# Two graph-attention layers on eight cores: new instruction orders, load order and PSUM banks, and the last softmax sums ahead of their values

## Chip, cores and metric

One Trainium2 chip, eight cores, one program on all of them. Each core takes four of the 32 graphs and all weights; the cores don't talk to each other. The metric is the device time of the slowest core in microseconds. Engines are named as the profile names them: PE (TensorE matmul) and PEld (its weight loads), DVE (VectorE), ACT (ScalarE), POOL (GpSimd), SP (the queue that issues all DMAs).

## The reference

Per graph: `x` is 256 nodes by 256 features, `adj` a 256 by 256 integer adjacency.

```python
h = relu(layernorm(x))                                   # layer 0
Wh = h @ W;  e = leaky(Wh@a1 [:,None] + Wh@a2 [None,:])  # slope 0.2
e = where(adj > 0, e, -9e15);  att = softmax(e, axis=1)
x = x + leaky(att @ Wh)
h = relu(layernorm(x))                                   # layer 1, 8 heads of 32
q, k, v = h @ Wq.T, h @ Wk.T, h @ Wv.T
c = softmax(where(adj != 0, q@k.T / sqrt(32), -inf)) @ v
gate = sigmoid(concat(c, h) @ Wg.T + bg)
x = x + gate * h + (1 - gate) * c
```

## The kernel before, in words

Nodes lie on 128 partitions in two tiles (T = 2), features in two halves (FT = 2). Every engine has one long list of steps, written out by hand at the end of its block; a step is a small function with arguments such as (half or head, graph, PSUM bank). There is no other scheduler: the order on an engine is that list, and the engines meet only at semaphores, on which each step waits for its inputs. So a step that waits holds everything behind it on its engine.

PSUM has eight banks of 128x512 f32. On PE, `take(k, step, *signal)` claims bank k, and first waits for the signal that frees what the bank held. The last arguments of PE's steps are banks.

The steps of one graph g, in the order of the data. **Layer 0:** `statistics(0,g)` and `normalise(0,g)` (DVE) make the centred, clipped input; `feature_transposes` (PE) and `features_out` (ACT or DVE) turn it; `products(t,g)` and `product_out` give WH; `sibling_rows`, `gat_leaky`, `gat_maxima` (with mask M0 of `gat_mask`), `column_exps`, `gat_inverse`, `gat_weights_norm` make the attention; `graph_sum` multiplies, `sum_leaky` takes it out, and `residual` adds it to X. **Layer 1:** `statistics(1,g)`, `inverse_std`, `normalise(1,g)`, `feature_transposes2`, `relu_high` and `relu_low` give h as a high and a low part; `qk_product(0 or 1,g)` and `values(g)` are each three products per pair, with weights that `weights(n)` splits in the same way (high part on ACT, low part on POOL or DVE). `scores(o,g)` computes four heads' scores into four banks, `score_max(u,g)` (DVE) adds mask MN (of `query_mask`) and takes each row's maximum, `max_parts`, `max_transposes` and `max_out` turn the maxima. `scores_t(o,g)` computes the scores again, transposed, with mask M1 (of `key_mask`), its copies MR on other partitions, and the maxima subtracted, all as products into the bank. `exps(u,g)` (ACT) takes the exponentials PT. `tile_sum(u,g)` (POOL or DVE) adds the two halves of PT into PA. `weighted(o,g)` multiplies PT with V into the left half of a bank and PA with ones, for the sums, into its right half, and signals both as one (`pv_mm`). `inverse_sum` (ACT) takes log and exponential of the sums; `attention_out` (DVE) multiplies, giving C. `gate_x` (from h, needs no C) and `gate_c` (from C) add up in the gate's bank; `gate_exp`, `gate_cut`, `gate_inverse` make the sigmoid G. `c_transposes` turns C, `difference` gives D = h - C and XC = X + C, `mix_product` D*G, `output` adds, `store` writes.

SP loads in a fixed order: for each graph x, adjt (the transposed adjacency) and adj, and the weights, each 256 KB. After the loads `spread_mask(g)` waits for M1 of graph g and issues the twelve copies to MR that `scores_t(o,g)` waits for. `keep_warm(n,k)` issues n products on PE that nobody reads. The core lines of the part that is changed beside the orders, on PE:

```python
                if added:
                    pe.wait_ge(p_add[FT * g + o], added)
                for t in range(T):
                    for r in range(HG):
                        if r >= added:
...
                last.then_inc(pv_mm, 1)
```

## Time and profile before

| | us |
|---|---|
| median of 3 runs | 110.75 (110.04 to 115.6) |
| the profiled execution: device time | 110.04 |
| its span, slowest core (core 4) | 108.2 |
| spans of the eight cores | 107.2 to 108.2 |
| PE / PEld busy | 96.7 (89%) / 71.1 (66%) |
| DVE / ACT / POOL busy | 73.2 (68%) / 62.5 (58%) / 47.2 (44%) |
| mean granted TensorE clock, core 4 | 0.993 |

The span is from the first to the last instruction of a core; 1.8 us of the device time lie around it. Matmuls are pipelined and their ends are modelled, so neighbouring ones overlap in the rows, and the step from one start to the next is what a matmul costs. The columns of the stretches are PE, PEld, DVE, ACT, POOL, then the granted clock, the DMA share and GB/s.

### The profile page before, as it was taken

To read this page: it belongs to the slowest core of one execution; us is meant where nothing else is said; L and a number is where in the kernel's file an instruction comes from. 1 tells how busy PE (TensorE), PEld (TensorE's weight loads), DVE (VectorE), ACT (ScalarE), POOL (GpSimd) and SP (SyncE) were. 2 spreads that over 40 slices of the span, in tenths; PEclk is the share of its full clock that TensorE was granted. 3 is DMA by queue.
4 is the path that set the end of the run, shared out by engine and by line. 5 is a ranking of instruction groups with operands and counts; after the bars stand their busy time and mean duration, and the time that the engine had idled before them with its cause. 6 is when DMAs were issued, how large, how long until landed. Compare 5 with 4: busy or idle time off the path is not lost.

```text
span 108.2 us, 2740 instructions; the slowest of 8 cores (107.2 to 108.2 us)
## 1 busy us (share of the span) xinstructions
PE 96.7 (89%) x989; PEld 71.1 (66%) x989; DVE 73.2 (68%) x275; ACT 62.5 (58%) x144; POOL 47.2 (44%) x55
## 2 busy tenths in 40 slices
PE   2999989983989999979999999999999999999900
PEld 1348757862978888657858787685867666577700
DVE  2558699979959975999968498390597115146761
ACT  4032999866697242498526536708379354785460
POOL 7006756999999620025300132505408370508400
PEclk9999999999999999999999999999999999999997
DMA  1899999412110000000111000111000300000222
GB/s 51 198 300 228 323 265 352 135 41 57 52 49 0 0 6 0 0 0 24 46 49 36 6 0 22 45 49 36 6 0 0 103 0 0 0 6 6 97 97 100
DMA packets 8464, 7.53 MB, mean 70 GB/s; under 512 B 1281, under 2 KB 8449, under 8 KB 8450
## 3 DMA queue, kind: packets, MB, share of 16 engines
q1 hardware_dynamic: 8450, 7.35, 23.6%
q8 instruction: 8, 0.13, 0.6%
q14 instruction: 6, 0.05, 0.2%
HBM read 4.72 MB, written 1.05 MB: 53 GB/s over the span
## 4 chain that ended last, share of the span: by engine, by line
PE 62%; DVE 17%; DMA 8%; ACT 4%; issue 3%; SPq 3%; DVEq 0%; ACTq 0%
DMA X<-in_x 8%; PE bank L252 8%; PE bank L295 7%; PE bank L283 6%; PE bank L145 6%; PE bank L147 6%; PE bank L146 6%; PE bank L339 5%; PE bank L208 3%; PE bank L305 3%; PE bank L278 3%; PE bank L275 3%; DVE E L472 2%; SPq L783 2%; DVE bst L447 2%
## 5 line engine op out<-in xcount | busy, mean ns | idle before, releaser
L755 POOL TENSOR_TENSOR PA<-PT 128x256 f32<-128x256 f32 x20 | 14.7, 747 | 34.5 <-ACT PT L661 34.4
L495 DVE CUSTOM_DVE_ANT_0 SM<-bank,MN 128x256 f32<-128x256 f32 x64 | 23.3, 419 | 8.1 <-PE bank L252 8.1
L661 ACT ACTIVATE PT<-bank 128x512 f32<-128x512 f32 x32 | 16.9, 600 | 8.3 <-PE bank L283 8.3
L734 POOL TENSOR_SCALAR M<-ADJT 128x512 bf16<-128x512 int32 x4 | 7.8, 1962 | 8.2 <-DMA ADJT<-in_adjt 8.1
L252 PE MATMUL bank<-KT,QT 32*128 32x256 f32 x128 | 9.1, 397 | 0.0
L295 PE MATMUL bank<-PT,V 128*32 128x256 f32 x128 | 8.6, 385 | 0.0
L283 PE MATMUL bank<-QT,KT 32*128 32x256 f32 x128 | 8.2, 374 | 0.0
L183 PE MATMUL bank<-w0s,HT 128*128 128x258 f32 (+1 forms) x32 | 8.1, 388 | 0.1
L447 DVE BATCH_NORM_STATS2 bst<-X 128x6 f32<-128x256 f32 x16 | 6.0, 415 | 3.2 <-DMA X<-in_x 3.2
L738 POOL TENSOR_SCALAR MN<-ADJ 128x512 bf16<-128x512 int32 x4 | 7.8, 1941 | 0.3
L339 PE MATMUL bank<-wgc,C 128*128 128x256 f32 x32 | 7.9, 389 | 0.0
L208 PE MATMUL bank<-WH,E 128*128 128x256 f32 x32 | 7.8, 386 | 0.0
L252 PEld LDWEIGHTS bank<-KT,QT 32*128 32x128 f32 x128 | 5.9, 184 | 2.1 <-issue 1.5
L513 DVE TENSOR_TENSOR PA<-PT 128x256 f32<-128x256 f32 x12 | 5.5, 470 | 2.6 <-ACT PT L661 2.5
L183 PEld LDWEIGHTS bank<-w0s,HT 128*128 128x128 f32 x32 | 5.8, 189 | 2.1 <-issue 1.2
L768 POOL TENSOR_TENSOR OUT<-D,XC 128x512 f32<-128x512 f32 x3 | 4.1, 1378 | 6.6 <-issue 4.5
L155 PE MATMUL bank<-identb 128*128 128x512 bf16 x12 | 5.0, 568 | 2.1 <-POOL identb L711 2.1
L339 PEld LDWEIGHTS bank<-wgc,C 128*128 128x128 f32 x32 | 5.8, 190 | 1.7 <-issue 1.1
L208 PEld LDWEIGHTS bank<-WH,E 128*128 128x128 f32 x32 | 5.7, 189 | 1.5 <-issue 0.8
L283 PEld LDWEIGHTS bank<-QT,KT 32*128 32x128 f32 x128 | 6.2, 184 | 0.7
L667 ACT ACTIVATE RI<-bank 128x256 f32<-128x256 f32 x8 | 3.1, 388 | 5.7 <-PE bank L305 5.7
L145 PE MATMUL bank<-H2h,wqh 128*128 128x256 f32 x16 | 4.8, 302 | 1.2 <-issue 1.2
(120 smaller groups left out, 248.4 us busy)
## 6 DMA issues: line engine op xcount, KB each, us to landing
MR<-M SPq DMA_DIRECT2D x48, 32.0 KB, 1.9
X<-in_x SPq DMA_DIRECT2D x4, 256.0 KB, 5.7
ADJT<-in_adjt SPq DMA_DIRECT2D x4, 256.0 KB, 7.6
ADJ<-in_adj SPq DMA_DIRECT2D x4, 256.0 KB, 7.3
out_dram<-OUT SPq DMA_DIRECT2D x3, 256.0 KB, 2.1
w0s<-in_w SPq DMA_DIRECT2D x1, 256.0 KB, 4.5
raw<-in_wq SPq DMA_DIRECT2D x1, 256.0 KB, 8.5
raw<-in_wk SPq DMA_DIRECT2D x1, 256.0 KB, 8.3
```

The costliest lines, as they stand in the source:

```text
L145: pe.matmul(ps, lh, rh, start=start and n == 0, stop=False)
L183: last = pe.matmul(ps[:, 0:n], HT[g % 2][:, f, t * P:(t + 1) * P], w0s[:, f, 0:n], start=(f == 0), stop=(f == FT - 1))
L208: last = pe.matmul(ps[:, t * F:(t + 1) * F], E0[g % 2][:, j, t * P:(t + 1) * P], WH[g % 2][:, j, 0:F], start=(j == 0), stop=(j == T - 1))
L252: last = pe.matmul(ps[r][:, t * N:(t + 1) * N], QT[g % 2][d, o, t * P:(t + 1) * P], KT[g % 2][d, o, :], start=True, stop=True)
L283: last = pe.matmul(ps[r][:, t * N:(t + 1) * N], KT[g % 2][d, o, t * P:(t + 1) * P], QT[g % 2][d, o, :], start=False, stop=(t == T - 1))
L295: pe.matmul(ps[r * DK:(r + 1) * DK, 0:N], V[g][:, t, o * P + r * DK:o * P + (r + 1) * DK], PT[HG * o + r][:, t, :], start=(t == 0), stop=( ...
L339: last = pe.matmul(ring["zt", g, t], C[g % 2][:, half, t * P:(t + 1) * P], wgc[:, half, :], start=False, stop=(half == FT - 1 and (t + 1) ...
L447: last = dve.bn_stats(bst[:, k, g, t, :], X[g][:, t, :])
L495: last = dve.tensor_tensor_reduce(out=SM[u][:, t, :], in0=ring["s", u, g][:, t * N:(t + 1) * N], in1=MN[g][:, t, :], scale=-1.0, scalar=BI ...
L661: act.activation(flat(PT[u][:, :, :]), ring["st", u, g][:, :], ACT.Exp, scale=SCALE).then_inc(p_exp, 1)
L734: pool.tensor_scalar(M0[g][:, :, :], ADJT[g][:, :, :], 0.0, NEG, ALU.is_le, ALU.mult).then_inc(m0_made[g], 1)
L755: pool.tensor_tensor(PA[u][:, :], PT[u][:, 0, :], PT[u][:, 1, :], ALU.add).then_inc(p_add[FT * g + u // HG], 1)
```

## The change

All five lists are rewritten: the orders on PE, DVE, ACT and POOL, the bank of nearly every PE step, and the order of SP's loads (`gat_mask`, `key_mask`, `query_mask` and others exist on both DVE and POOL, and change places). What each engine has more or less of: PE six `keep_warm` calls with 15 products for three with 12, the rest the same; DVE four `gat_mask`, two `query_mask` and one `key_mask` for four `key_mask`, 20 tile sums for 12, the outputs of graphs 0 and 2 added, one `mix_product` of a whole graph for two, `weights(2)` added, one `features_out` and one `gat_weights_norm` fewer; ACT one `features_out` and two `gat_weights_norm` more; POOL the other way round: 12 tile sums for 20, five masks for eight, three `weights` for four, one `gat_weights_norm` for two, two mixed products for one, one output for three.

The sums are taken out of `weighted` into a step of their own, `sums(o,g)`, that follows it; for the last four heads (o = 1, g = 3) it comes ahead of `weighted` and writes a bank of its own with a semaphore of its own, `sum_mm`. `difference` is cut in two: D stays, and XC is made by `carry`. `gate_c` is given an argument that no call uses. At the end of PE's list `gate_c(3,.)` now stands ahead of `c_transposes(3)`. On DVE the first steps, up to `normalise(0, 1)`, are as before.

```diff
-            def weighted(o, g, k, added=0):
+            def weighted(o, g, k):
 
                 if o == 0:
                     pe.wait_ge(v_out, g + 1)
@@ -292,18 +293,21 @@
                 ps = take(k, ("pv", o, g), c_out, FT * g + o + 1)
                 for t in range(T):
                     for r in range(HG):
-                        pe.matmul(ps[r * DK:(r + 1) * DK, 0:N], V[g][:, t, o * P + r * DK:o * P + (r + 1) * DK],
-                                  PT[HG * o + r][:, t, :], start=(t == 0), stop=(t == T - 1))
-                if added:
-                    pe.wait_ge(p_add[FT * g + o], added)
-                for t in range(T):
-                    for r in range(HG):
-                        if r >= added:
-                            last = pe.matmul(ps[r * DK:(r + 1) * DK, N:2 * N], ones[:, :], PT[HG * o + r][:, t, :],
-                                             start=(t == 0), stop=(t == T - 1))
-                        elif t == T - 1:
-                            last = pe.matmul(ps[r * DK:(r + 1) * DK, N:2 * N], ones[:, :], PA[HG * o + r][:, :], start=True, stop=True)
-                last.then_inc(pv_mm, 1)
+                        last = pe.matmul(ps[r * DK:(r + 1) * DK, 0:N], V[g][:, t, o * P + r * DK:o * P + (r + 1) * DK],
+                                         PT[HG * o + r][:, t, :], start=(t == 0), stop=(t == T - 1))
+                if LAST_FIRST and (o, g) == (FT - 1, GRAPHS - 1):
+                    last.then_inc(pv_mm, 1)
+
+            def sums(o, g, k=None):
+
+                pe.wait_ge(p_add[FT * g + o], HG)
+                if k is None:
+                    ps = ring["pv", o, g]
+                else:
+                    ps = take(k, ("sum", o, g), r_log, FT * g + o + 1)
+                for r in range(HG):
+                    last = pe.matmul(ps[r * DK:(r + 1) * DK, N:2 * N], ones[:, :], PA[HG * o + r][:, :], start=True, stop=True)
+                last.then_inc(pv_mm if k is None else sum_mm, 1)
...
+            keep_warm(10, 0); feature_transposes(0, 0); vector_rows(1); products(0, 0, 2); products(1, 0, 3)
+            first_columns(); feature_transposes(1, 4); sibling_rows(0, 5); products(0, 1, 6); feature_transposes(2, 7)
+            products(1, 1, 0); keep_warm(1, 1); products(0, 2, 1); sibling_rows(1, 2); keep_warm(1, 3)
+            graph_sum(0, 3); feature_transposes(3, 4); products(1, 2, 5); products(0, 3, 6); products(1, 3, 7)
+            keep_warm(1, 0); sibling_rows(2, 0); feature_transposes2(0, 2); graph_sum(1, 3); qk_product(0, 0, 4)
+            qk_product(1, 0, 1); values(0, 5); scores(0, 0, 2, 0, 3, 6); sibling_rows(3, 7); feature_transposes2(1, 1)
+            graph_sum(2, 4); scores(1, 0, 2, 7, 0, 5); values(1, 1); qk_product(0, 1, 3); qk_product(1, 1, 4)
+            max_transposes(0, 6); keep_warm(1, 2); bias_rows(2); scores_t(0, 0, 7, 0, 5, 3); feature_transposes2(2, 6)
+            graph_sum(3, 1); scores_t(1, 0, 7, 2, 0, 5); scores(0, 1, 3, 6, 4, 1); qk_product(1, 2, 7)
+            qk_product(0, 2, 2); feature_transposes2(3, 3); scores(1, 1, 0, 6, 5, 7); weighted(0, 0, 4); sums(0, 0)
+            weighted(1, 0, 2); sums(1, 0); scores(0, 2, 1, 0, 6, 5); values(2, 3); max_transposes(1, 7); values(3, 1)
+            scores_t(0, 1, 0, 3, 6, 7); scores(1, 2, 5, 4, 2, 1); qk_product(1, 3, 0); scores_t(1, 1, 3, 6, 5, 7)
+            qk_product(0, 3, 4); gate_x(0, 3); scores(0, 3, 6, 5, 2, 4); weighted(0, 1, 0); sums(0, 1)
+            max_transposes(2, 1); gate_c(0); scores_t(0, 2, 6, 5, 1, 2); scores(1, 3, 0, 7, 4, 3); weighted(1, 1, 6)
+            sums(1, 1); scores_t(1, 2, 5, 1, 0, 2); weighted(0, 2, 7); sums(0, 2); gate_x(1, 4); max_transposes(3, 3)
+            gate_c(1); c_transposes(0, 6); scores_t(0, 3, 5, 1, 0, 3); weighted(1, 2, 2); sums(1, 2)
+            scores_t(1, 3, 4, 7, 5, 1); c_transposes(1, 0); gate_x(2, 3); gate_c(2); c_transposes(2, 4)
+            weighted(0, 3, 6); sums(0, 3); sums(1, 3, 7); weighted(1, 3, 2); gate_x(3, 5, 1); gate_c(3, 0)
+            gate_c(3, 1); c_transposes(3, 3); keep_warm(1, 0)
...
 
             def attention_out(o, g):
                 dve.wait_ge(r_inv, FT * g + o + 1)
+                if LAST_FIRST and (o, g) == (FT - 1, GRAPHS - 1):
+                    dve.wait_ge(pv_mm, FT * GRAPHS)
...
+            def carry(g):
+
+                dve.wait_ge(c_t, g + 1)
+                if g >= 2:
+                    dve.wait_ge(fin[g - 2], T)
+                ps = ring["c", g][:, :]
                 dve.tensor_tensor(flat(XC[g % 2][:, :, :]), ps, flat(X[g][:, :, :]), ALU.add).then_inc(xc_made, 1)
...
+            statistics(0, 2); normalise(0, 2); gat_mask(0); gat_maxima(0); features_out(2); gat_inverse(0)
+            gat_weights_norm(0); statistics(0, 3); normalise(0, 3); gat_mask(1); gat_maxima(1); residual(0)
+            statistics(1, 0); gat_inverse(1); normalise(1, 0); query_mask(0); gat_mask(3); relu_low(0); gat_mask(2)
+            gat_maxima(2); residual(1); weights(2); statistics(1, 1); gat_inverse(2); normalise(1, 1); score_max(0, 0)
+            score_max(1, 0); gat_maxima(3); relu_low(1); score_max(2, 0); score_max(3, 0); gat_inverse(3)
+            score_max(4, 0); score_max(5, 0); score_max(6, 0); score_max(7, 0); max_parts(0); query_mask(1)
+            statistics(1, 2); normalise(1, 2); gate_bias(); relu_low(2); residual(3); statistics(1, 3)
+            score_max(0, 1); score_max(1, 1); normalise(1, 3); score_max(2, 1); score_max(3, 1); tile_sum(7, 0)
+            score_max(4, 1); score_max(5, 1); score_max(6, 1); relu_low(3); score_max(7, 1); max_parts(1)
+            score_max(0, 2); score_max(1, 2); score_max(2, 2); score_max(3, 2); attention_out(0, 0)
+            attention_out(1, 0); score_max(4, 2); score_max(5, 2); tile_sum(4, 1); score_max(6, 2); tile_sum(0, 1)
+            tile_sum(1, 1); score_max(7, 2); tile_sum(3, 1); tile_sum(5, 1); max_parts(2); score_max(0, 3)
+            tile_sum(6, 1); score_max(1, 3); score_max(2, 3); attention_out(0, 1); score_max(3, 3); key_mask(3)
+            tile_sum(7, 1); score_max(4, 3); score_max(5, 3); score_max(6, 3); tile_sum(0, 2); score_max(7, 3)
+            max_parts(3); gate_cut(0); attention_out(1, 1); tile_sum(6, 2); tile_sum(7, 2); tile_sum(5, 2)
+            attention_out(0, 2); difference(0); tile_sum(4, 2); tile_sum(3, 3); gate_cut(1); tile_sum(1, 3)
+            tile_sum(0, 3); carry(0); attention_out(1, 2); difference(1); tile_sum(4, 3); tile_sum(2, 3)
+            mix_product(1); tile_sum(6, 3); output(0); tile_sum(7, 3); gate_cut(2); carry(1); attention_out(0, 3)
+            difference(2); carry(2); attention_out(1, 3); output(2); gate_cut(3, 0); gate_cut(3, 1); difference(3)
+            carry(3); mix_product(3, 0); mix_product(3, 1); output(3, 0); output(3, 1)
...
             def inverse_sum(o, g):
-                act.wait_ge(pv_mm, FT * g + o + 1)
+                own = LAST_FIRST and (o, g) == (FT - 1, GRAPHS - 1)
+                if own:
+                    act.wait_ge(sum_mm, 1)
+                else:
+                    act.wait_ge(pv_mm, FT * g + o + 1)
                 if g:
                     act.wait_ge(c_out, FT * (g - 1) + o + 1)
-                act.activation(RI[:, o, :], ring["pv", o, g][:, N:2 * N], ACT.Ln).then_inc(r_log, 1)
+                act.activation(RI[:, o, :], ring["sum" if own else "pv", o, g][:, N:2 * N], ACT.Ln).then_inc(r_log, 1)
...
+            features_out(0); inverse_std(0, 0); weights(1); product_out(0, 0); product_out(1, 0); features_out(1)
+            gat_leaky(0); inverse_std(0, 1); product_out(0, 1); column_exps(0); product_out(1, 1); inverse_std(0, 2)
+            gat_leaky(1); weights(0); sum_leaky(0); features_out(3); column_exps(1); product_out(0, 2)
+            inverse_std(1, 0); product_out(1, 2); gat_weights_norm(1); inverse_std(0, 3); relu_high(0); weights(2)
+            gat_leaky(2); sum_leaky(1); product_out(0, 3); column_exps(2); product_out(1, 3); qk_out(1, 0)
+            qk_out(0, 0); inverse_std(1, 1); gat_leaky(3); relu_high(1); value_out(0); column_exps(3); sum_leaky(2)
+            qk_out(0, 1); max_out(0); inverse_std(1, 2); gat_weights_norm(3); value_out(1); exps(0, 0); exps(1, 0)
+            exps(2, 0); relu_high(2); exps(3, 0); qk_out(1, 1); sum_leaky(3); exps(4, 0); exps(5, 0)
+            inverse_std(1, 3); exps(6, 0); exps(7, 0); qk_out(1, 2); qk_out(0, 2); relu_high(3); weights(3)
+            inverse_sum(0, 0); inverse_sum(1, 0); value_out(2); max_out(1); value_out(3); exps(0, 1); exps(1, 1)
+            exps(2, 1); exps(3, 1); exps(4, 1); exps(5, 1); exps(6, 1); qk_out(0, 3); qk_out(1, 3); inverse_sum(0, 1)
+            max_out(2); exps(7, 1); gate_exp(0); exps(0, 2); exps(1, 2); exps(2, 2); exps(3, 2); inverse_sum(1, 1)
+            gate_inverse(0); exps(4, 2); inverse_sum(0, 2); exps(5, 2); exps(6, 2); max_out(3); exps(7, 2)
+            gate_exp(1); exps(0, 3); exps(1, 3); exps(2, 3); exps(3, 3); inverse_sum(1, 2); exps(4, 3); exps(5, 3)
+            exps(6, 3); exps(7, 3); gate_inverse(1); gate_exp(2); inverse_sum(0, 3); gate_inverse(2)
+            inverse_sum(1, 3); gate_exp(3, 0); gate_exp(3, 1); gate_inverse(3, 0); gate_inverse(3, 1)
...
+            zeros(); weights(0); weights(1); key_mask(0); gat_weights_norm(2); residual(2); query_mask(2)
+            tile_sum(2, 0); key_mask(1); tile_sum(1, 0); key_mask(2); tile_sum(0, 0); tile_sum(3, 0); tile_sum(6, 0)
+            tile_sum(5, 0); tile_sum(4, 0); query_mask(3); weights(3); tile_sum(2, 1); tile_sum(1, 2); tile_sum(2, 2)
+            tile_sum(3, 2); tile_sum(5, 3); mix_product(0); mix_product(2); output(1)
...
+            load_graph(0, "x"); load_graph(1, "x"); load_a0(); load_w0(); load_weights(1); load_graph(2, "x")
+            load_graph(0, "adjt"); load_graph(3, "x"); load_graph(1, "adj"); load_weights(0); load_graph(1, "adjt")
+            load_graph(3, "adj"); load_graph(2, "adjt"); load_graph(0, "adj"); load_graph(3, "adjt"); load_weights(4)
+            load_weights(3); load_bias(); load_weights(2); load_graph(2, "adj"); spread_mask(0); spread_mask(1)
+            spread_mask(2); spread_mask(3); store(0); store(1); store(2); store(3, 0); store(3, 1)
```

## Rows read from the trace of the kernel before

**Rows 1.** The chain that ended last, by engine.

```profile
PE 62%; DVE 17%; DMA 8%; ACT 4%; issue 3%; SPq 3%; DVEq 0%; ACTq 0%
```

**Rows 2.** Busy time by stretch: us, then each engine's busy time (x instructions).

```profile
5.90:31.40 25.50, 22.44 (x122) 17.44 (x122) 21.51 (x68) 18.30 (x49) 19.05 (x13) 1.00 0.64 183
31.40:102.60 71.20, 70.53 (x861) 52.44 (x860) 46.87 (x191) 40.50 (x87) 25.76 (x29) 1.00 0.08 21
102.60:108.20 5.60, 0.00 (x0) 0.00 (x0) 2.34 (x7) 1.94 (x5) 0.35 (x1) 0.85 0.27 95
```

**Rows 3.** Who waited for whom, PE, 31.4 to 102.7 us.

```profile
PE bank L217 <- DVE XN L465: 0.4, 1, 0.4
PE bank L275 <- ACT PT L661: 0.3, 1, 0.3
```

**Rows 4.** Instructions in order of time: start us, us; the last is the chain's.

```profile
20.73 0.68 DVE L482 TENSOR_TENSOR X<-X,HR 128x512 f32<-128x512 f32 x1
...
23.53 1.41 DVE L465 TENSOR_SCALAR XN<-X,mv,rstd 128x256 f32<-128x256 f32 x2 [0.60 <-ACT rstd L594]
...
25.00 0.66 PE L217 MATMUL bank<-ident,XN 128*128 128x128 f32 x4 [1.04 <-DVE XN L465]
...
32.77 1.07 PE bank L252 x16
```

**Rows 5.** The first nine idle products on TensorE, in order of time.

```profile
2.14 4.02 PE L155 MATMUL bank<-identb 128*128 128x512 bf16 x9 [2.14 <-POOL identb L711]
```

**Rows 6.** Groups of instructions by line and form: busy us, mean ns.

```profile
L755 POOL TENSOR_TENSOR PA<-PT 128x256 f32<-128x256 f32 x20 | 14.7, 747 | 34.5 <-ACT PT L661 34.4
L734 POOL TENSOR_SCALAR M<-ADJT 128x512 bf16<-128x512 int32 x4 | 7.8, 1962 | 8.2 <-DMA ADJT<-in_adjt 8.1
L513 DVE TENSOR_TENSOR PA<-PT 128x256 f32<-128x256 f32 x12 | 5.5, 470 | 2.6 <-ACT PT L661 2.5
L417 DVE TENSOR_SCALAR M<-ADJT 128x512 bf16<-128x512 int32 x4 | 2.6, 662 | 0.0
L422 DVE TENSOR_SCALAR WH<-WH,ri 128x256 f32<-128x256 f32 x4 | 1.6, 447 | 0.1
L541 DVE TENSOR_TENSOR D<-D,G 128x512 f32<-128x512 f32 x2 | 1.4, 692 | 0.9 <-ACT G L683 0.9
```

**Rows 7.** Pieces of the chain, 74 to 94 us: start us, us.

```profile
74.81 1.08 PE bank L252 x16
...
82.69 0.23 PE bank L324
84.28 0.36 PE bank L275 x16
...
85.94 0.43 PE bank L324
...
87.75 1.00 PE bank L295 x16
...
89.18 0.59 PE bank L349 x4
...
91.43 1.92 PE bank L339 x8
```

**Rows 8.** The twelve mask copies of the last graph on the DMA queue.

```profile
65.75 8.05 SPq L806 DMA_DIRECT2D MR<-M  x12
```

**Rows 9.** The end, in order of time.

```profile
99.52 0.42 DVE L520 TENSOR_TENSOR C<-bank,RI 128x256 f32<-128x256 f32 x1 [0.70 <-ACT RI L669]
...
100.69 1.89 PE L339 MATMUL bank<-wgc,C 128*128 128x256 f32 x8
...
105.36 0.42 DVE L548 TENSOR_TENSOR OUT<-D,XC 128x256 f32<-128x256 f32 x1
```

**Rows 10.** A masked minimum (ns min/median/max), and the GpSimd instruction beside its longest.

```profile
L472 DVE CUSTOM_DVE_ANT_0 E<-E,M x8: 393/412/1536, 13.5 to 33.5; 128x256 f32<-128x256 f32 x8
...
28.16 1.29 POOL L729 TENSOR_TENSOR wgl<-raw,wgh 128x512 fp32r<-128x512 f32 x1
```

More of the change, by code:

```diff
@@ L330, in gate_x, with gate_c @@
                 ring["zn", g] = n
-            def gate_c(g, f=None):
+            def gate_c(g, f=None, tile=None):
                 for half in range(FT) if f is None else (f,):
@@ L337, in gate_c @@
                         pe.wait_ge(w_in[4], 16)
-                    for t in range(T):
+                    for t in range(T) if tile is None else (tile,):
                         last = pe.matmul(ring["zt", g, t], C[g % 2][:, half, t * P:(t + 1) * P], wgc[:, half, :],
@@ L358, in _ @@
-            qk_product(0, 0, 7); sibling_rows(3, 3); qk_product(1, 0, 5); feature_transposes2(1, 1); values(0, 2)
-            scores(0, 0, 4, 6, 0, 7); qk_product(0, 1, 5); scores(1, 0, 1, 3, 2, 4); qk_product(1, 1, 6)
-            values(1, 5); scores(0, 1, 0, 7, 1, 6); graph_sum(2, 3); max_transposes(0, 5); graph_sum(3, 2)
-            scores_t(0, 0, 4, 0, 3, 5); feature_transposes2(2, 7); scores_t(1, 0, 2, 4, 1, 0)
-            scores(1, 1, 6, 3, 5, 7); qk_product(0, 2, 2); qk_product(1, 2, 4); weighted(0, 0, 6, added=4)
@@ L363, in _ @@
-            scores(0, 2, 1, 0, 2, 3); weighted(1, 0, 4, added=4); feature_transposes2(3, 5); max_transposes(1, 7)
-            values(2, 1); scores_t(0, 1, 6, 0, 4, 7); scores(1, 2, 2, 1, 3, 5); c_transposes(0, 6)
-            qk_product(0, 3, 0); scores_t(1, 1, 2, 4, 7, 1); qk_product(1, 3, 3); weighted(0, 1, 5, added=4)
-            scores(0, 3, 0, 2, 6, 4); max_transposes(2, 3); gate_x(0, 7); scores_t(0, 2, 1, 3, 0, 5)
-            weighted(1, 1, 2, added=4); scores(1, 3, 6, 1, 4, 3); gate_c(0); values(3, 0)
@@ L368, in _ @@
-            scores_t(1, 2, 5, 6, 7, 1); weighted(0, 2, 4, added=4); max_transposes(3, 3); gate_x(1, 0)
-            scores_t(0, 3, 5, 6, 7, 3); gate_x(2, 2); weighted(1, 2, 1, added=4); c_transposes(1, 5)
-            scores_t(1, 3, 6, 7, 4, 3); gate_c(1); weighted(0, 3, 6, added=4); gate_c(2); c_transposes(2, 5)
-            weighted(1, 3, 1, added=4); gate_x(3, 7, 4); c_transposes(3, 3); gate_c(3, 0); gate_c(3, 1)
+            keep_warm(10, 0); feature_transposes(0, 0); vector_rows(1); products(0, 0, 2); products(1, 0, 3)
@@ L550, in _ @@
             selections(); statistics(0, 0); normalise(0, 0); statistics(0, 1); gat_vectors(); normalise(0, 1)
-            key_mask(0); statistics(0, 2); statistics(0, 3); gat_maxima(0); normalise(0, 2); normalise(0, 3)
-            features_out(2); gat_inverse(0); gat_weights_norm(0); gat_maxima(1); key_mask(1); features_out(3)
-            key_mask(2); gat_inverse(1); gat_weights_norm(1); residual(0); key_mask(3); statistics(1, 0)
-            normalise(1, 0); gate_bias(); relu_low(0); statistics(1, 1); gat_maxima(2); normalise(1, 1)
@@ L683, in gate_inverse @@
                 act.activation(v, v, ACT.Exp, scale=-1.0).then_inc(g_made, step(t))
-            inverse_std(0, 0); features_out(0); inverse_std(0, 1); product_out(0, 0); product_out(1, 0)
-            features_out(1); gat_leaky(0); inverse_std(0, 2); product_out(0, 1); inverse_std(0, 3)
-            product_out(1, 1); column_exps(0); gat_leaky(1); weights(0); column_exps(1); sum_leaky(0); weights(1)
-            weights(2); weights(3); inverse_std(1, 0); sum_leaky(1); product_out(0, 2); product_out(1, 2)
```

49 lines of the change are left out of this document (2 added, 47 removed).

## The prediction

> **What bounds the kernel now.** I read the chain by engine first: 62% of the span is PE, 17% DVE [rows 1]. Then the stretches. From 31.4 to 102.6 us PE is busy for 70.53 of 71.20 us, while DVE has 46.87, ACT 40.50 and POOL 25.76 [rows 2]; PE waits there only twice, 0.4 and 0.3 us [rows 3]. So for 71 us the kernel is a row of matmuls without holes, and the other four engines only have to keep up. Two parts are not like that. In the **head**, 5.9 to 31.4 us, PE is busy for 22.44 of 25.50 us, some of it with products that nobody reads, and DVE for 21.51 us [rows 2]: layer 0 and the second layer norm go back and forth between PE, DVE and ACT, and PE waits for the normalised X of graph 0 (1.04 us) [rows 4]. In the **tail**, the last 5.6 us, PE does nothing [rows 2].
>
> From this follows the frame of the sum. The change takes no product away and adds three idle ones. So PE's work after the head stays, and the time moves only by (a) how early the head lets PE start its long row, (b) waits that come into the row, (c) the tail.
>
> **The head.** I walked the new lists of the five engines side by side, each step with the duration of its kind before. Only the result at the points that matter stands here.
> - The first call of `keep_warm` has ten products for nine. Nine took 4.02 us, so 0.45 us each [rows 5]; the first transposes go 0.4 us later, and with them `gat_vectors` on DVE. It is absorbed: the new order has x of graph 1 ahead of the weights of layer 0 and only then waits for other things.
> - `graph_sum(0)` comes at the same time as before (17.2 us): what it waits for is `gat_weights_norm(0)` on DVE, which has the same steps in front of it but for x of graph 3 (moved behind) and `gat_mask(0)` (moved in front, 0.66 us [rows 6]).
> - From there the new order is more direct. The residual of graph 0 started at 20.73 us [rows 4]; a DVE mask and a copy stood ahead of it. Now it can start at 19.85. The second normalisation of graph 0 ended at 24.94 us [rows 4]. Now the two steps of ACT that give its factor stand behind `features_out(3)`, `column_exps(1)` and a product copy, so only about 1.0 us is left of the lead: 23.9 us. By this I take it as slow as before (1.41 us for two instructions [rows 4]); with both at the mean of unhindered ones it would be 23.3.
> - Behind it on PE stand the transposes (0.66 us), the wait for h's low part, hidden by `graph_sum(1)` (1.93), two q and k products (1.42 each) and the values (1.42). The transposes, with a sibling row ahead, end at 24.85. 24.85 + 1.93 + 2.84 + 1.42 = 31.0 us for the first scores, against 32.77 [rows 4]. ACT comes out at the same time with q and k (30.7), so it is no earlier.
> - But before, by 32.77 us, PE had also done the sibling rows of graph 3 and the transposes of graph 1, 0.3 + 0.6 us, which now come later. Head: 32.77 - 31.0 - 0.9 = **0.85 us gained**.
>
> **DVE takes over work from POOL.** Per instruction: tile sum 747 ns on POOL, 470 on DVE; mask 1962 and 662 [rows 6]. DVE gets 8 x 0.47 (tile sums) + 3 x 0.66 (masks) + 0.69 (one whole-graph elementwise step, net of five) - 2 x 0.45 (one `gat_weights_norm` fewer) = **5.5 us more**, 73.2 to 78.7 us or 73% of the span. POOL loses about 16 us. Neither is on the path while PE's row has no holes: cover is the 24 us by which DVE is idle from 31.4 to 102.6 us [rows 2]. If that cover is used up somewhere, each us of DVE's lateness beyond the local reserve is one on PE.
>
> **Reserves in the long row.** By the walk no PE step waits, but several come close. (1) `scores(0,1)` takes the bank of `graph_sum(3)`, freed 0.3 us ahead. (2) `sums(1,3)` now stands ahead of the last product: DVE's last tile sum stands behind `mix_product(1)` and `output(0)` and ends 0.8 us ahead. (3) On ACT `gate_inverse(0)` waits for `gate_cut(0)`, which stands behind `max_parts(3)` on DVE, and four exponentials of graph 2 stand behind it; they end 0.6 us before `weighted(1,2)`. (4) `key_mask(1)` on POOL stands behind a tile sum of graph 0; its copies land 3.5 us ahead of `scores_t(0,1)`. (5) `key_mask(3)` on DVE now stands behind `attention_out(0,1)`, which waits for `weighted(0,1)`. From the end of that to `scores_t(0,3)` PE has, at their prices [rows 7]: gate_c 1.92 twice, scores_t 1.66 (84.28 to 85.94) twice, weighted with sums 1.43 (87.75 to 89.18) twice, scores 1.08, gate_x 1.6, transposes 0.59, and 0.4 for maxima: 13.7 us. In that time: inverse sum 0.85, C 0.4 and a maximum 0.7 with their waits 2.3 in all, the mask 0.45, twelve copies to issue 8.05 [rows 8], and 1.9 us until the last has landed (the median from issue to landing on the page): 12.7. Reserve 1.0 us.
>
> The waits of before in the row (0.3 us at the scores of graph 0 [rows 3]) go; one idle product (0.2 us) stands in the row. Stretch: 0, from -0.3 to what the rivals say.
>
> **The sums ahead of the last product.** Where before the sums ended, C of the last heads was ready at 99.94 us, and `gate_c` with it not before 100.69 [rows 9], since `gate_x(3)` filled the time: PE didn't wait for the sums. The new order shortens the path sums, log, exponential, C by the 1.0 us of the product [rows 7], but nobody waits for that path, so I cost it at nothing; without `gate_x` as a cover it would be worth up to 1.0 us. It adds a wait ahead of `weighted(1,3)`, reserve (2).
>
> **The tail.** Before: last gate product at 102.58, last output of DVE at 105.78, end 108.2 [rows 9]; 5.6 us. Now the last work of PE is the transposes of C, 0.6 us behind the gate. Two paths: gate, as before, -0.6 + 3.2 + 2.4 = 5.0 us from PE's end; transposes, D, XC, two mixed products, two outputs on DVE, 0.1 + 0.6 + 0.6 + 0.7 + 0.9 = 2.9, + 2.4 = 5.3. The longer sets it: **0.3 us gained**, at most 0.6, and nothing if ACT's gates for graph 2 push those for graph 3.
>
> **Sum.** 108.2 - 0.85 - 0.3 + 0.2 = 107.25 us of span; with the 1.84 around it, 109.1. Against the profiled execution's 110.04 it is -0.9%, against the median of three (110.75) -1.5%. The median after may lie a little above its fastest run, as before; I say **109.2 us**. A measurement of this kernel can tell about 2% from no change.
>
> **Rivals.**
> - *Slower: the copies of mask 3 come late.* Place: reserve (5). For it: 5.5 us more on DVE, and DVE has instructions that last far longer than their kind: 1536 ns against a median of 412, beside a GpSimd instruction that ends with it [rows 10]. Against it: DVE was idle for a third of the row. It decides from 1.0 us of lateness at `key_mask(3)`; if none of the 5.5 us is hidden ahead of it, PE stands for 4.5 us: 109.1 + 4.5 = **113.6**. From 2 us of lateness the kernel is no better than before. Chance 0.14.
> - *The reserves break one by one.* (1) to (3) are each under 0.8 us, and the walk has no slack for latencies; two of them broken by some 0.7 us: 109.1 + 1.4 = **110.5**, no change. Chance 0.2.
> - *Faster: the head gains in full.* The long instructions on DVE up to 33 us come to 1.12 [rows 10] + 0.75 in the normalisation [rows 4], and others like them. If they go because POOL is idle from 24.5 to 29.5 us in the new lists, the second normalisation ends at 23.3 or earlier and the chain behind it is PE's alone: 0.6 us, and as much again for graph 1 and in `gat_weights_norm(0)`: 109.1 - 1.6 = **107.5**. Chance 0.2.
> - *The sums do something after all*, as PE's end comes earlier than DVE's and ACT's queues: 0 to 1.0 us, inside the ranges above.
>
> That DVE and POOL hold each other up is a rule too: the Trainium skill, Advanced Engine Details and Errata, section VectorE Performance Modes, says that the second SBUF port of VectorE is shared with GpSimd, so that two-port instructions and GpSimd's block each other. The pair in [rows 10] looks like this. By that rule the move of work from POOL to DVE would pay twice, and 107.5 would be the time.
>
> **Chances and range.** Forecast (108.3 to 110.0) 0.46; reserves 0.2; late copies 0.14; full head 0.2. Leaving out the worst of the late copies and the best of the full head gives 107.2 to 112.0. Faster by over 2% (under 108.5) is the full head and a sliver of the forecast: 0.24. Slower by over 2% (over 113.0) is the upper half of the late copies and accidents: 0.1. Within: 0.66.
>
> **What would show it.** Right: first scores on PE near 31 us; PE busy over 98% from there to the end; DVE's share near 73%; transposes of C as PE's last work before an idle product, some 5.3 us before the end. Wrong: PE waiting for DMA or SP's copies at `scores_t(0,3)`, or for tile sums at `sums(1,3)`; first scores before 30 us (full head) or after 32; a tail that is as long as before because ACT, not DVE, ends it.

## The result and the profile after

| | before | after |
|---|---|---|
| device time | 110.04 to 111.67 us (5 runs) | median 108.7 us, 108.13 to 109.31 (12 runs) |
| ratio after/before | | 0.981, 95% interval 0.976 to 0.987 |
| profiled execution | 110.04 us, span 108.2 | 109.31 us, span 107.3 |
| spans of its cores | 107.2 to 108.2 us, mean 107.7 | 104.6 to 107.3 us, mean 105.95 |

Seven of the twelve runs of the kernel before that were taken beside it were in a slower state of the chip (115.05 to 115.92 us); such runs are left out here and below. The changed kernel is 1.9% faster. The forecast was 109.2 us, 1.4% under the 110.75 it was set against: the sign is right and the time lies in the range. The forecast ratio, 0.986, still lies inside the interval of the measured one, so the total alone doesn't show that the gain is larger than forecast; the parts below do.

The changed kernel's page, with the columns of before; the stretches of its slowest core, core 2, answer to [rows 2]:
```profile
PE 96.4 (90%) x992; PEld 71.9 (67%) x992; DVE 77.1 (72%) x285; ACT 63.8 (59%) x149; POOL 32.1 (30%) x41
...
PE 56%; DVE 19%; ACT 10%; DMA 6%; issue 3%; SPq 1%; POOL 1%; DVEq 0%; POOLq 0%; ACTq 0%
```
```profile
5.90:31.40 25.50, 23.13 (x127) 18.43 (x127) 17.86 (x63) 19.00 (x53) 6.81 (x6) 0.93 0.55 163
31.40:102.00 70.60, 69.52 (x859) 52.15 (x859) 54.40 (x207) 42.54 (x94) 23.25 (x22) 1.00 0.10 27
102.00:107.30 5.30, 0.00 (x0) 0.00 (x0) 2.24 (x6) 1.01 (x3) 0.00 (x0) 0.69 0.36 126
```
DVE's 77.1 us (72%) are near the forecast 78.7 (73%), POOL's are down to 32.1. PE's long row is as full as before, and the tail has no PE. But this core is not like the other seven: its clock was low early on. The reader should look at all cores before reading one:
```profile
core 1: 104.6 us, clock 0.997
core 2: 107.3 us, clock 0.969
...
core 4: 106.2 us, clock 0.977
...
```
So I cut each core's span at the same five steps and took the mean of eight cores (own sums from the timelines, minimum and maximum in brackets):

| from ... to | before | after |
|---|---|---|
| span's start to first layer-0 product | 7.83 | 7.88 |
| ... to `graph_sum(0)` | 9.11 (8.74-9.93) | 8.05 (7.84-9.52); 7.84 on seven cores |
| ... to second-norm transposes of graph 0 | 7.32 (7.08-7.67) | 6.95 |
| ... to first scores | 7.47 | 6.54 |
| ... to the last gate product's end | 69.96 | 69.56 |
| ... to the span's end | 6.00 (5.62-6.37) | 6.97 (6.38-7.62) |

The head gives 2.36 us, the long row 0.40, and the tail takes 0.97 back: -1.74 us with the 0.05 at the start. Of the head's gain, 0.93 (7.47 to 6.54) is work that was only put off, as forecast.

**Head.** DVE of core 4 from 9.8 us, first of before, then of after. Columns: start, duration, engine, line, operation, idle time before with its releaser. The third fence is PE of after.
```profile
9.89 0.61 DVE L461 TENSOR_SCALAR XN<-X,mv 128x256 f32<-128x256 f32 x2
10.42 0.42 DVE L417 TENSOR_SCALAR M<-ADJT 128x512 bf16<-128x512 int32 x1
...
12.55 0.75 DVE L447 BATCH_NORM_STATS2 bst<-X 128x6 f32<-128x256 f32 x2 [0.77 <-DMA X<-in_x]
...
13.51 0.39 DVE L472 CUSTOM_DVE_ANT_0 E<-E,M 128x256 f32<-128x256 f32 x1
...
14.17 1.49 DVE L461 TENSOR_SCALAR XN<-X,mv 128x256 f32<-128x256 f32 x4
15.58 0.68 DVE L439 COPY HT<-bank 128x512 f32<-128x512 f32 x1
...
16.37 0.86 DVE L422 TENSOR_SCALAR WH<-WH,ri 128x256 f32<-128x256 f32 x2
```
```profile
10.89 0.62 DVE L465 TENSOR_SCALAR XN<-X,mv 128x256 f32<-128x256 f32 x2
11.42 0.42 DVE L413 TENSOR_SCALAR M<-ADJT 128x512 bf16<-128x512 int32 x1
12.51 0.43 DVE L476 CUSTOM_DVE_ANT_0 E<-E,M 128x256 f32<-128x256 f32 x1 [0.66 <-ACT E L627]
...
13.35 0.69 DVE L443 COPY HT<-bank 128x512 f32<-128x512 f32 x1
...
14.65 0.62 DVE L426 TENSOR_SCALAR WH<-WH,ri 128x256 f32<-128x256 f32 x2
```
```profile
12.72 0.60 PE L164 MATMUL bank<-ident,XN 128*128 128x128 f32 x4
...
15.55 1.89 PE L209 MATMUL bank<-WH,E 128*128 128x256 f32 x8
```
Before, DVE took the statistics of graphs 2 and 3, then graph 0's maxima (L472), and only behind them normalised graphs 2 and 3 (1.49 us for both). After, graph 2 is normalised as soon as its statistics are there (10.89), in time in which DVE would wait for ACT's scores E anyway (0.66 us idle are left ahead of the maxima). The mask takes no extra time: before, `key_mask(0)` stood in the place in which `gat_mask(0)` stands now, 0.42 us each on this core. What follows on PE are the transposes of graph 2. They start 6.3 to 7.5 us after the first product on the eight cores of before, with a mean of 6.63, and 5.01 or 5.02 us after it on seven cores of after. From there to `graph_sum(0)` (L209) PE has no more waits after; `gat_weights_norm(0)` ends at 15.27, 0.28 us before it. The wait of 0.77 us for x of graph 3 is seen on this core of before alone, and on four others the maxima wait for ACT although the statistics of graph 3 stand ahead of them.

**Tail.** Core 4 of after from 97 us, DVE, POOL and SP's queue:
```profile
97.05 1.27 POOL L784 TENSOR_TENSOR OUT<-D,XC 128x512 f32<-128x512 f32 x1
97.17 1.68 DVE L561 TENSOR_TENSOR OUT<-D,XC 128x512 f32<-128x512 f32 x1 [0.36 <-POOL D L777]
...
98.34 5.10 SPq L826 DMA_DIRECT2D out_dram<-OUT  x4
...
101.86 0.76 DVE L561 TENSOR_TENSOR OUT<-D,XC 128x256 f32<-128x256 f32 x2 [0.61 <-DMA out_dram<-OUT]
```
`output(2)` on DVE takes 1.68 us beside `output(1)` on POOL, where the same form takes 0.68 alone; so on all eight cores. The store of graph 1 can't go before 98.34, and on five of eight cores the last outputs, which reuse its buffer, wait 0.42 to 0.67 us until it has landed. From gate's end to the last output's end the mean grew from 3.2 to 3.8 us, from there to the span's end from 2.8 to 3.2.

### The profile page after: what moved, and what is told of

It is laid out like the page before. It is cut to its first block, busy times and chain, and to the rows that moved or that the text cites. A ratio compares the mean times of both kernels' runs of the same rounds, so it can differ in the third digit from the quotient of the medians.

```text
span 107.3 us, 2750 instructions; the slowest of 8 cores (104.6 to 107.3 us)
## 1 busy us (share of the span) xinstructions
PE 96.4 (90%) x992; PEld 71.9 (67%) x992; DVE 77.1 (72%) x285; ACT 63.8 (59%) x149; POOL 32.1 (30%) x41
## 4 chain that ended last, share of the span: by engine, by line
PE 56%; DVE 19%; ACT 10%; DMA 6%; issue 3%; SPq 1%; POOL 1%; DVEq 0%; POOLq 0%; ACTq 0%
PE bank L296 6%; PE bank L184 6%; DVE SM L499 6%; DMA w0s<-in_w 6%; PE bank L253 6%; PE bank L146 5%; PE bank L343 5%; PE bank L284 5%; PE bank L147 4%; PE bank L148 4%; PE bank L309 3%; DVE XN L469 3%; PE bank L279 2%; PE bank L276 2%; DVE bst L451 2%
## 5 line engine op out<-in xcount | busy, mean ns | idle before, releaser
L771 POOL TENSOR_TENSOR PA<-PT 128x256 f32<-128x256 f32 x12 | 8.8, 749 | 36.2 <-ACT PT L673 36.0
L517 DVE TENSOR_TENSOR PA<-PT 128x256 f32<-128x256 f32 x20 | 9.8, 510 | 8.1 <-ACT PT L673 8.1
L184 PE MATMUL bank<-w0s,HT 128*128 128x258 f32 (+1 forms) x32 | 9.8, 452 | 1.1 <-DMA w0s<-in_w 0.8
L184 PEld LDWEIGHTS bank<-w0s,HT 128*128 128x128 f32 x32 | 6.7, 222 | 3.5 <-DMA w0s<-in_w 1.6
L209 PE MATMUL bank<-WH,E 128*128 128x256 f32 x32 | 7.6, 379 | 0.0
L156 PE MATMUL bank<-identb 128*128 128x512 bf16 x15 | 5.6, 491 | 2.1 <-POOL identb L727 2.1
L741 POOL TENSOR_TENSOR wql<-raw,wqh 128x256 fp32r<-128x256 f32 x2 | 2.4, 1220 | 17.0 <-ACT wqh L596 17.0
L209 PEld LDWEIGHTS bank<-WH,E 128*128 128x128 f32 x32 | 5.8, 189 | 0.7
L469 DVE TENSOR_SCALAR XN<-X,mv,rstd 128x256 f32<-128x256 f32 x8 | 4.5, 609 | 2.3 <-ACT rstd L606 2.3
L296 PEld LDWEIGHTS bank<-PT,V 128*32 128x32 f32 x128 | 3.6, 109 | 3.5 <-issue 1.5
L758 POOL TENSOR_SCALAR M<-ADJT 128x512 bf16<-128x512 int32 x3 | 5.8, 1924 | 0.3
```

The source lines that it names most:

```text
L184: last = pe.matmul(ps[:, 0:n], HT[g % 2][:, f, t * P:(t + 1) * P], w0s[:, f, 0:n], start=(f == 0), stop=(f == FT - 1))
L209: last = pe.matmul(ps[:, t * F:(t + 1) * F], E0[g % 2][:, j, t * P:(t + 1) * P], WH[g % 2][:, j, 0:F], start=(j == 0), stop=(j == T - 1))
L296: last = pe.matmul(ps[r * DK:(r + 1) * DK, 0:N], V[g][:, t, o * P + r * DK:o * P + (r + 1) * DK], PT[HG * o + r][:, t, :], start=(t == 0), ...
L469: last = dve.tensor_scalar(XN2[g][:, t, :], X[g][:, t, :], mv[:, 1, g, t, 0:1], rstd[:, 1, g, t:t + 1], ALU.subtract, ALU.mult)
L517: dve.tensor_tensor(PA[u][:, :], PT[u][:, 0, :], PT[u][:, 1, :], ALU.add).then_inc(p_add[FT * g + u // HG], 1)
L771: pool.tensor_tensor(PA[u][:, :], PT[u][:, 0, :], PT[u][:, 1, :], ALU.add).then_inc(p_add[FT * g + u // HG], 1)
```

## The experiments

All are the changed kernel with the edit shown, except the sums alone, which is an edit of the kernel before. The unedited changed kernel ran again beside three of them (the sums alone, the combination, mask 3 late). The others were timed in other sets of runs, so for them the distances within the trace count more than a few tenths of a us of the total.

**The changed kernel again.** No edit.

> The changed kernel itself, timed once more beside the others of this call, so that they can be compared with it on one chip. Expected: 108.4 to 109.0 us, and in the tail the same wait of DVE's last outputs, 0.4 to 0.7 us, for the landing of graph 1's store.

Measured: 108.88 us (108.18 to 109.01, 6 runs). Eight cores: 7.84 or 7.85 us from the first product to `graph_sum(0)`, 69.56 to the gate's end, 6.93 behind it; no clock fell in the head.

**DVE's order in the head put back: the statistics of graph 3 ahead of the maxima, and both normalisations, that of graph 2 too, behind them.**
```
-statistics(0, 2); normalise(0, 2); gat_mask(0); gat_maxima(0); features_out(2); gat_inverse(0)
-gat_weights_norm(0); statistics(0, 3); normalise(0, 3); gat_mask(1)
+statistics(0, 2); gat_mask(0); statistics(0, 3); gat_maxima(0); normalise(0, 2); normalise(0, 3)
+features_out(2); gat_inverse(0); gat_weights_norm(0); gat_mask(1)
```


> The changed kernel with DVE's statistics and normalisation of x of graph 3 put back where the kernel before had them, ahead of graph 0's maxima and behind graph 2's normalisation. From first products to graph_sum(0) the kernel before took 8.7 to 9.9 us on the eight cores, the changed one 7.84 on seven of them: 1.2 us that the forecast did not see. Theory: x of graph 3 lands at 12.5 us and held graph 0's maxima, and its normalisation stood ahead of the features of graph 2; with it put back the distance is 8.8 to 9.4 us, and the device time rises by 0.5 to 1.2 us. Rival: the two idle products ahead of the sibling rows made the difference, and the distance stays under 8.2.

Measured: 110.25 us (109.89 to 110.74), 1.4 over the changed kernel again, 1.55 over its 108.7. On every core 9.06 or 9.07 us from first product to `graph_sum(0)`, where the changed kernel has 7.84 and the kernel before had a mean of 9.11. Up to the first scores 0.9 us of the 1.2 are left (22.26 for 21.34 us), as the next stretch is shorter (6.68 for 6.95). PE and DVE of core 4:
```profile
14.51 0.66 PE L164 MATMUL bank<-ident,XN 128*128 128x128 f32 x4 [1.00 <-DVE XN L465]
...
17.40 1.89 PE L209 MATMUL bank<-WH,E 128*128 128x256 f32 x8
```
```profile
12.50 0.25 DVE L455 BATCH_NORM_AGGREGATE mv<-bst 128x2 f32<-128x6 f32 x2
13.15 0.42 DVE L476 CUSTOM_DVE_ANT_0 E<-E,M 128x256 f32<-128x256 f32 x1 [0.40 <-ACT E L627]
...
13.84 1.14 DVE L465 TENSOR_SCALAR XN<-X,mv 128x256 f32<-128x256 f32 x4
15.21 0.69 DVE L443 COPY HT<-bank 128x512 f32<-128x512 f32 x1 [0.22 <-PE bank L164]
```
The edit moves three steps, and the rows tell them apart. The statistics of graph 3 cost nothing: they are done 0.40 us before ACT's scores, and the maxima start 4.8 us after the first product here as in the changed kernel. Graph 2's normalisation costs the time: PE stands 1.00 us for it on all eight cores, its transposes start at 6.17 us for 5.01, and `graph_sum(0)` follows 2.89 us behind them (2.83 in the changed kernel). The normalisation of graph 3 behind it doesn't hold the copy, which then waits 0.22 us for PE. So where graph 2's normalisation stands in DVE's order is the head's unforeseen gain. That the total equals that of before is in part chance: there the transposes came at a mean of 6.63 us and `graph_sum(0)` 2.48 behind them. The three steps were not run one by one.

**Two idle products back ahead of the sibling rows.**
```
+keep_warm(2, 5);   # between feature_transposes(1, 4) and sibling_rows(0, 5)
```


> The changed kernel with the two idle products of PE put back ahead of graph 0's sibling rows (0.44 us). Theory: they delay the sibling rows, which on seven cores wait for ACT's product copy until 0.3 to 0.4 us after the transposes anyway, so the distance from first products to graph_sum(0) grows by 0.1 to 0.4 us from 7.84 and the device time by as much. Rival: the distance grows by 1 us or more, and these products are the head's gain.

Measured: 109.09 us (108.5 to 109.45). The distance to `graph_sum(0)` stays 7.84; the next one grows by 0.3 (7.27 for 6.95). They do a little harm, 0.2 to 0.4 us by the medians, which is hardly more than the spread.

**POOL's output(1) ahead of mix_product(2).**
```
-tile_sum(5, 3); mix_product(0); mix_product(2); output(1)
+tile_sum(5, 3); mix_product(0); output(1); mix_product(2)
```


> The changed kernel with POOL's output of graph 1 ahead of its mixed product of graph 2. In the profile after, core 0: DVE's output of graph 2 takes 1.69 us for 0.68 beside POOL's output of graph 1, and DVE's last outputs wait 0.42 us until the store of graph 1, issued at 98.65, has landed. Theory: the tail is longer than forecast (6.5 us from PE's last transposes instead of 5.3) because of this order; with it changed the store of graph 1 goes out 1 to 2.6 us earlier, the output of graph 2 takes 0.7 us, and the tail and the device time fall by 0.6 to 1.0 us against the changed kernel. Rival: the gates of graph 3 (ACT and DVE) end the tail anyway, and it falls by 0.3 us at most.

Measured: 108.07 us (107.81 to 109.03), ratio to before 0.978 [0.969, 0.988]. DVE of core 4:
```profile
97.20 0.69 DVE L561 TENSOR_TENSOR OUT<-D,XC 128x512 f32<-128x512 f32 x1 [0.37 <-POOL D L777]
...
101.11 0.75 DVE L561 TENSOR_TENSOR OUT<-D,XC 128x256 f32<-128x256 f32 x2
```
0.69 for 1.68 us, and no wait for the DMA on any core; the tail's mean is 6.48 for 6.97. Both named causes are shown, worth 0.5 us together; they were not run apart. The 0.4 us between the last output and the end did not change (3.2); I didn't vary it.

**The last sums behind the product again.**
```
-LAST_FIRST = True
+LAST_FIRST = False
-sums(0, 3); sums(1, 3, 7); weighted(1, 3, 2);
+sums(0, 3); weighted(1, 3, 2); sums(1, 3);
```


> The changed kernel with the last four heads' sums behind their product with the values again, in the same bank and with the same semaphore. Theory (as forecast): nobody waits for the sums, since the x part of the last gate covers them; the time stays within 0.3 us, and PE's wait for DVE's last tile sum ahead of the sums (0.5 us on core 2) goes. Rival: the path from the sums to the last C decides, and the time rises by 0.5 to 1.0 us.

Measured: 108.52 us (108.16 to 108.68; one of 120.32 is left out), ratio 0.979 [0.971, 0.987]. First scores to gate's end: 69.32 for 69.56 us, tail 6.75 for 6.97. PE of core 4, first of after, then of this kernel:
```profile
91.99 1.07 PE L296 MATMUL bank<-PT,V 128*32 128x256 f32 x16
92.88 1.27 PE L309 MATMUL bank<-PA,ones 128*32 128x256 f32 x16
93.97 1.05 PE L296 MATMUL bank<-PT,V 128*32 128x256 f32 x16
```
```profile
91.51 1.07 PE L296 MATMUL bank<-PT,V 128*32 128x256 f32 x16
92.40 0.61 PE L309 MATMUL bank<-PA,ones 128*32 128x256 f32 x8
92.83 1.05 PE L296 MATMUL bank<-PT,V 128*32 128x256 f32 x16
93.69 0.61 PE L309 MATMUL bank<-PA,ones 128*32 128x256 f32 x8
```
The block of four steps lasts 3.03 us with the sums ahead (91.99 to 95.02) and 2.79 with them behind (91.51 to 94.30). The titled step gains nothing; it costs perhaps 0.2 us.

**The sums ahead alone, in the kernel before.**
```
+last_sums(0);            # bank 0, a semaphore of its own
 weighted(1, 3, 1, added=4); gate_x(3, 7, 4); c_transposes(3, 3); gate_c(3, 0)
```
The waits of ACT and DVE are changed with it, as in the changed kernel.

> The kernel before with one edit: the last four heads' sums ahead of their product with the values, in a bank and with a semaphore of their own, the orders as they were. Theory (as forecast): nobody waits for the sums, the time stays within 0.3 us of the kernel before (fast runs 110.0 to 111.7), and C of the last heads is ready 0.6 to 1.0 us earlier. Rival: the path from the sums decides and the time falls by 0.5 to 1.0 us.

Measured: 111.04, 111.13 and 111.35 us, inside the range of the kernel before. Core 4:
```profile
97.72 0.42 DVE L533 TENSOR_TENSOR C<-bank,RI 128x256 f32<-128x256 f32 x1
...
99.24 0.60 PE L360 MATMUL bank<-ident,C 128*128 128x128 f32 x4
99.68 1.89 PE L350 MATMUL bank<-wgc,C 128*128 128x256 f32 x8
```
C is ready at 98.14 us, 1.1 ahead of its first reader, the transposes. Before it was ready at 99.94, 0.3 us ahead of the transposes at 100.25 and 0.75 ahead of the gate [rows 9]. First scores to gate's end: 69.90 for 69.96. PE doesn't wait at the end of the shorter path. But ACT and DVE get to their last steps earlier: from the gate's end to the last output's end it is 2.99 or 3.00 us on all eight cores, for 3.20 or 3.21 before. So the sums ahead gain 0.2 us there, too little for the total to show.

**POOL's order in the head, first try.**
```
-zeros(); weights(0); weights(1); key_mask(0);
+zeros(); weights(1); key_mask(0); weights(0);
```


> The changed kernel with POOL's list beginning with the low part of the k weights and the first key mask, and the low part of the q weights behind them; before, the q weights' part stood first and POOL was idle until 17 to 19 us. Theory: DVE and POOL hold each other up, and POOL's two steps between 20 and 24 us lengthen DVE's second normalisation of graph 0 (1.50 us for 0.74); with POOL done by then it takes 0.8 us, first scores come 0.5 to 0.7 us earlier, and the device time falls by about as much. Rival: the normalisation is slow for itself, or ACT holds the chain: first scores and the time stay within 0.2 us.

Measured: 109.49 us (108.72 to 109.68), ratio 0.988 [0.981, 0.996]: 0.8 slower. The second normalisation of graph 0 takes a mean of 0.73 us for 1.50, but the step ahead pays. Core 1, DVE with POOL, then PE's stretches (columns: length, busy, granted clock, DMA share, GB/s):
```profile
9.13 1.71 POOL L741 TENSOR_TENSOR wkl<-raw,wkh 128x256 fp32r<-128x256 f32 x2 [6.29 <-ACT wkh L596]
...
9.38 1.61 DVE L465 TENSOR_SCALAR XN<-X,mv 128x256 f32<-128x256 f32 x2
```
```profile
12.00:14.00 2.00, 1.52 (x5) 0.71 1.04 312
14.00:16.00 2.00, 2.00 (x8) 0.50 0.98 322
```
XN takes 1.61 us for 0.61, PE waits 0.47 and then 0.56 us, and behind that the granted clock is 0.50: 10.15 us to `graph_sum(0)` on this core, 8.70 in the mean. Core 2 did the same (10.14); cores 4 and 7 had the same two waits and kept their clock (8.46 and 8.49). The collision was moved, not removed.

**The combination: output(1) first, sums behind, and POOL's key mask ahead of both weights.**
```
-zeros(); weights(0); weights(1); key_mask(0);
+zeros(); key_mask(0); weights(0); weights(1);
-mix_product(0); mix_product(2); output(1)
+mix_product(0); output(1); mix_product(2)
-LAST_FIRST = True
+LAST_FIRST = False   # with sums(1, 3) behind weighted(1, 3)
```


> The changed kernel with three edits: POOL's output of graph 1 ahead of its mixed product of graph 2 (alone: some 0.6 us less), the last sums behind their product again (alone: 0 to 0.2 us less), and the first key mask alone at the front of POOL's list, so that POOL is done with its three head steps 1.9 us earlier. Theory: the second normalisation of graph 0 takes under 1.1 us for 1.50 and first scores come 0.4 us earlier after the first products than in the changed kernel (21.35 us), while the early mask meets no DVE instruction that matters; device time 107.3 to 107.9. Rival: the early mask lengthens the DVE steps of 11 to 13 us as in the kernel with both steps early (first product to graph_sum(0) 8.1 to 10.1 us for 7.84), and the time is that of the first edit alone, 108.1, or worse.

Measured: **107.47 us** (107.14 to 107.82), 1.4 under the changed kernel run beside it, the best of all. Normalisation 1.14 us for 1.50 with nothing lost ahead of it; core 4:
```profile
20.99 1.14 DVE L469 TENSOR_SCALAR XN<-X,mv,rstd 128x256 f32<-128x256 f32 x2 [0.55 <-ACT rstd L606]
```
Means of the stretches from first product to span's end: 7.85, 6.58 (for 6.96), 6.53, 69.39 (for 69.56), 6.49 (for 6.93).

**w0 loaded second.**
```
-load_graph(0, "x"); load_graph(1, "x"); load_a0(); load_w0(); load_weights(1)
+load_graph(0, "x"); load_a0(); load_w0(); load_graph(1, "x"); load_weights(1)
```


> The changed kernel with the load of the layer 0 weights again ahead of x of graph 1, all else the same. In the profile after, every core's first products start when these weights land, 7.3 to 8.3 us, and on the slowest core (8.3 us) the granted clock falls to 0.61 and 0.54 between 8 and 12 us. Theory: the load order costs the slowest core some 2 us and the others up to 0.5 us; with it undone the weights land near 7.1 us, no core shows a clock under 1.00 before 31 us, and the device time falls by 0.3 to 1.3 us against the changed kernel. Rival: x of graph 1 comes later by as much, its statistics then stand ahead of the weight vectors on DVE, and the time stays within 0.3 us.

Measured: 108.91 us (108.76 to 109.56), ratio 0.985 [0.978, 0.992]. First products at a mean of 7.98 us for 7.88. The rival happened on four cores: `graph_sum(0)` came 8.09 to 8.94 us behind them, not 7.84. The total doesn't tell the two orders apart.

**w0 loaded late, without and with idle products in the wait.**
```
+load_weights(1); load_graph(2, "x"); load_w0()   # both
+keep_warm(10, 5);                                # second kernel, ahead of products(0, 0)
```


> The changed kernel with the load of layer 0's weights two places later, behind the k weights and x of graph 2. In the profile after every core's span moves one for one with the start of its first products (7.28 us: 104.6; 8.32 us: 106.5), and on one core a wait of 0.80 us there was followed by four microseconds at the 1.2 GHz level. Theory: the weights land near 9.5 to 10 us, all cores' first products start there, 1.5 to 2.2 us later; on most cores the granted clock then falls for some microseconds, as PE has stood idle for 2 us or more, at 1.7 us; device time 110.5 to 112.5. Rival without the clock: only the delay, 109.9 to 110.9.

> The kernel with the late load of layer 0's weights, and ten idle products on PE (2.2 us at the higher clock level) in front of the first products, in the time in which PE waits for them. Theory: the clock stays at 1.00 through the head on all cores, first products take 1.99 us for eight everywhere, and what is left is the delay of the load: device time 0.5 to 1.7 us under that of the kernel with the late load alone. Rival: the clock doesn't fall there at all, and both take the same time.

Measured: without, 111.79 and 113.32 us (113.59 and 113.90 are left out), the second above the upper bound that I had given; with, 110.68 us (110.49 to 111.07). PE's stretches of a core 4 that waited 1.50 us for w0, then of the core 4 with idle products (columns: length, busy, granted clock, DMA share, GB/s):
```profile
8.00:10.00 2.00, 0.75 (x2) 0.80 0.96 248
10.00:12.00 2.00, 2.00 (x7) 0.50 1.07 287
12.00:14.00 2.00, 2.00 (x15) 0.85 0.96 279
```
```profile
8.00:10.00 2.00, 2.00 (x8) 1.00 0.84 238
10.00:12.00 2.00, 2.00 (x11) 1.00 1.00 287
```
Without, PE waited 0.88 to 2.29 us for w0 and seven of eight cores fell to 0.50 (1.2 GHz) behind the wait; with idle products none did, although their first products started 0.7 us later (mean 10.23 for 9.57). From there to `graph_sum(0)` the means are 10.06 and 7.73 us; the slowest cores' spans 111.3 and 108.6, the mean spans 109.1 and 107.8.

**Mask 3 late.**
```
-score_max(3, 3); key_mask(3)
+score_max(3, 3)
-max_parts(3); gate_cut(0)
+max_parts(3); key_mask(3); gate_cut(0)
```


> The changed kernel with DVE's key mask of graph 3 moved from behind a score maximum of graph 3 to behind the last of them. In the profile after, core 0, the mask is at 71.9 us, its twelve copies are issued from 72.34 to 80.40 and land 1.9 us later, and scores_t(0,3) starts at 83.3: a reserve of 1.0 us, as forecast. Theory: the mask comes some 6.2 us later, at 78.1; PE then waits for the copies until about 88.3 us, 5 us, and the device time is 113.2 to 114.0 us. Rival: the copies need not have landed in full or PE's row has other slack, and the time rises by less than 3 us.

Measured: 114.42 us (114.27 to 114.72), 5.5 over the changed kernel. Core 0: SP's copies and PE, then PE's stretches:
```profile
79.38 7.48 SPq L819 DMA_DIRECT2D MR<-M  x12
...
88.14 0.60 PE L276 MATMUL bank<-M,identb 32*32 32x512 bf16 x1 [4.19 <-DMA MR<-M]
```
```profile
86.00:88.00 2.00, 0.00 (x0) 0.64 0.19 49
88.00:90.00 2.00, 1.86 (x28) 0.50 0.03 8
90.00:92.00 2.00, 2.00 (x20) 0.50 0.00 0
```
The wait is 4.0 to 4.2 us on all cores, and first scores to gate's end grew by 6.07 in the mean (75.63 for 69.56): the other 1.9 us are products behind the wait, where the clock was 0.50 (1.2 GHz) on all cores for some time.

## Why the forecast was right in sign and too small

- **The step that failed: "`graph_sum(0)` comes at the same time as before".** It comes 1.27 us sooner after the first product on seven cores, 1.06 in the mean. What it was said to wait for, `gat_weights_norm(0)` on DVE, is done 0.28 us earlier. I had compared what stands in front of that step in the two lists: x of graph 3 out, one mask in. But the mask replaces another of the same length, and with the order put back the statistics of graph 3 cost nothing in front of the maxima. What I left out is the order among the steps that stay: graph 2's normalisation moved from behind the maxima, which wait for ACT, to ahead of them, and PE, which needs it for its transposes, no longer waits. With DVE's order put back PE stands 1.00 us for it and the distance is 9.06 us on every core.
- **The rest of the head was right.** From `graph_sum(0)` to the transposes I had 6.99 us, measured 6.95; to the first scores 6.8, measured 6.54. The second normalisation took 1.50 us, 1.41 had been taken. The rival of the full head, 1.6 us more, is near in size (from the first product to the first scores it is 21.3 us on seven cores; I had 22.7, which is 31.0 less 8.29, the first product of core 4) and had another cause: the long instructions stayed. First scores came at 28.6 to 29.6 us on seven cores and at 31.3 on core 2.
- **The tail was wrong: "0.3 us gained".** With the gate ended 0.6 us earlier relative to the transposes, I had the rest of the span grow by some 0.3 us; it grew by 0.97. The path by which I had it end (transposes, D, XC, mixed products, outputs) is the one that ends it, but I had left out that `output(3)` needs the store of graph 1 landed, and that POOL's `output(1)` now falls on DVE's `output(2)`. Those two are 0.5 us (shown), the last 0.4 lie behind the last output (not varied). It hid 0.7 us of the head's gain.
- **The sums ahead are worth nothing: right for PE in the kernel before**, where it waits for nobody at that place. There they gain 0.2 us of the tail, which I had left to a rival; in the changed kernel they cost about 0.2, through reserve (2): PE's weight load waited 0.50 us for DVE's last tile sum on core 4, where I had 0.8 to spare.
- **Late copies of mask 3: rightly not taken.** Reserve (5) can now be read off. The step was moved by 6.3 us net of the later head, issuing took 0.6 less (7.48 for 8.06), PE waited 4.2: reserve 1.5 us for the forecast 1.0. The price, forecast for a stall of its length alone, lacks the slow products behind it (1.9 us).
- **Reserves one by one: didn't happen**, but for the part of (2). The row stayed full: 69.56 for 69.96, with 0.9 of deferred work in, 0.6 of transposes and the waits of before out.
- **DVE's 5.5 us more: 3.9 measured**, off the path, as forecast. On the port rule the changed kernel and the two that move POOL's steps speak clearly: the same DVE instruction pair took 0.73, 1.14 or 1.50 us, by what of POOL ran beside it. That is what the Trainium skill says in Advanced Engine Details and Errata, section VectorE Performance Modes: the second port is shared and the two block each other. The forecast from it, that less POOL work pays a second time, is not borne out: what remained of POOL still fell on the critical pair.
- **The profiled span, 107.25 forecast and 107.3 measured, agrees by accident.** Its slowest core is the one whose clock fell: w0 landed late there, PE waited 0.80 us, and the first eight products took 3.68 us for 1.99. With 105.8 to 106.5 us on most others, the missed 1.3 us of the head were hidden by a 1.7 us that the forecast didn't have either.
